# Eight-core four-layer kernel: first loads on two queues, norms in streams of their own, an early table load, half of the first turned weights copied by VectorE

### Which function is being tuned?

```python
# layer 0: attention over 256 columns, 8 heads of 64 channels
mu, var = mean(x), var(x)                        # over the whole sample
xn = (x - mu) * rsqrt(var + eps) * gamma + beta
q = Wq @ xn + bq;  k, v = split(Wkv @ context + bkv)
att = softmax(q.T @ k / 8)                       # 256 x 256 for each of the 8 heads
x = x + Wo @ (att @ v) + bo
# layer 1: RWKV-style time mixing (a scan over the 64 rows) and channel mixing
# layer 2: self attention, cross attention (16 heads each), MLP with gelu
# layer 3: a small cross attention with one head, scaled by alpha
```

### What does the change do?

- The load of the folded query weights (384 KB) and that of the column constants are issued by ScalarE's queue, at its start; before, SP issued both among its own.
- ScalarE runs an Exp on a two-element tile ahead of its wait for the constants, and so its table load comes there.
- Group 0's and group 1's means on TensorE, and both sample norms on VectorE, are generators of their own. In TensorE's new order the two means of group 0 stand right behind the first fold.
- Of the first 32 (sample, head) steps VectorE copies every second one's turned weights, ScalarE the others; before, VectorE copied every fourth. The later 32 stay as they were.
- The orders of all four engines are new.

```diff
-TURNED_BY_ACT = [i % 4 != 3 for i in range(len(HEADS))]
+TURNED_BY_ACT = [i % 2 == 0 if i < G_HEADS else i % 4 != 3 for i in range(len(HEADS))]
 TURNS = dict(
     tensor=(
-        (0, 5), (1, 3), (0, 1), (1, 1), (2, 2), (1, 1), (2, 1), (0, 1), (2, 1), (1, 2), (0, 1), (1, 1), (2, 1), (1, 1), (2, 1), (3, 2), (1, 1),
...
+        (0, 1), (6, 2), (0, 2), (1, 2), (6, 1), (1, 1), (0, 1), (6, 1), (1, 1), (2, 2), (1, 1), (2, 2), (1, 3), (2, 2), (1, 2), (2, 2), (3, 2),
...
     scalar=(
-        (0, 1), (1, 1), (2, 3), (0, 1), (2, 1), (3, 1), (2, 1), (3, 1), (2, 3), (1, 1), (3, 1), (1, 2), (2, 2), (3, 3), (2, 2), (3, 1), (2, 1),
...
+        (0, 1), (1, 1), (2, 3), (0, 1), (2, 2), (3, 1), (2, 3), (1, 1), (3, 1), (1, 2), (3, 1), (2, 2), (3, 1), (2, 4), (4, 1), (3, 2), (1, 1),
...
     vector=(
-        (0, 7), (1, 1), (2, 4), (3, 1), (2, 1), (3, 1), (2, 2), (3, 1), (2, 1), (1, 1), (0, 1), (1, 1), (4, 1), (3, 1), (1, 1), (0, 1), (2, 3),
...
+        (8, 5), (0, 2), (1, 1), (2, 2), (8, 1), (2, 1), (3, 1), (2, 2), (3, 1), (2, 1), (4, 1), (2, 2), (8, 1), (3, 1), (1, 1), (4, 1), (1, 2),
...
+        warm = sb("warm", PAIRS)
...
             samples(0, x_n, x, ld_x[0])
-            weights(fold_w[:, 0:N_QK], 0, N_QK, ld_qk)
             weights(wts[:, 0:N_WTS0 - N_FOLD], N_FOLD, N_WTS0, ld_id)
-            sp.dma_start(cols[:], cols_d).then_inc(ld_cols, 16)
             samples(0, c_n, ctx, ld_ctx[0])
...
# TensorE: out of l0_fold ...
-                for k in range(2):
-                    if k == 0:
-                        pe.wait_ge(ld_id, 16)
-                    pe.wait_ge(l0_stat, k + 1)
-                    mm(stats[0][:, 2 * k:2 * k + 2], w("mean64"), st0[:, :, 6 + k], start=True, stop=True).then_inc(l0_mean, 1)
-                    yield
...
# ... and into a generator of its own
+            def l0_means():
+                pe.wait_ge(ld_id, 16)
+                for g in range(NG):
+                    for k in range(2):
+                        pe.wait_ge(l0_stat, 2 * g + k + 1)
+                        mm(stats[g][:, 2 * k:2 * k + 2], w("mean64"), st0[:, :, 6 + k], start=True, stop=True).then_inc(l0_mean, 1)
+                        yield
...
# ScalarE
+            act.dma_start(fold_w[:, 0:N_QK], wts_d[:, 0:N_QK]).then_inc(ld_qk, 16)
+            act.dma_start(cols[:], cols_d).then_inc(ld_cols, 16)
+            act.wait_ge(const_p, 1)
+
+            A(warm[:], nhalf[:], ACT.Exp)
             act.wait_ge(ld_cols, 16)
-            act.wait_ge(const_p, 1)
...
# VectorE
+            def l0_norms():
+                yield from l0_norm(0)
+                yield from l0_norm(1)
+
             def l0_fold():
-                yield from l0_norm(0)
...
-                yield from l0_norm(1)
```

More of the change, by code:

```diff
@@ L122 @@
     scalar=(
[8 rows of a table removed]
[8 rows of a table added]
     ),
     gpsimd=(
-        (0, 1), (1, 7), (0, 1), (1, 29), (2, 1), (1, 3), (2, 2), (1, 1), (2, 1), (1, 2), (2, 1), (1, 5), (2, 1), (1, 17), (2, 1), (3, 7), (2, 6),
-        (3, 1), (2, 2), (3, 1), (2, 4), (3, 5), (2, 2), (3, 8),
+        (0, 1), (1, 6), (0, 1), (1, 30), (2, 1), (1, 2), (2, 1), (1, 1), (2, 1), (1, 1), (2, 3), (1, 24), (2, 1), (3, 7), (2, 6), (3, 1), (2, 2),
+        (3, 1), (2, 4), (3, 5), (2, 2), (3, 8),
     ),
     vector=(
[11 rows of a table removed]
[12 rows of a table added]
     ),
@@ L832, in main @@
                 yield from layer3(g)
-            in_turns((l0_fold(), l0_scores(), l0_turn(), l0_values(), main(0), main(1)), TURNS["tensor"])
+            in_turns((l0_fold(), l0_scores(), l0_turn(), l0_values(), main(0), main(1), l0_means()), TURNS["tensor"])
         @block.scalar
@@ L1475, in main @@
                 yield from layer3(g)
-            in_turns((l0_fold(), l0_copies(), l0_maxima(), l0_reciprocals(), l0_turned(), l0_residual(), main(0), main(1)), TURNS["vector"])
+            in_turns((l0_fold(), l0_copies(), l0_maxima(), l0_reciprocals(), l0_turned(), l0_residual(), main(0), main(1), l0_norms()), TURNS["vector"])
 def value_order():
```

### What did one profiled run look like?

The page is one execution under the profiler, slowest core; times in us unless marked ns, Lnnn a source line. Parts: engine busy times, 40 slices in busy tenths (PEclk is TensorE's granted clock), DMA queues, the critical chain, the costliest instruction groups (busy, mean ns, idle before and its releaser), DMA issues.

```text
span 363.5 us, 6454 instructions; the slowest of 8 cores (357.8 to 363.5 us)
## 1 busy us (share of the span) xinstructions
PE 309.0 (85%) x2430; PEld 222.3 (61%) x2430; DVE 220.3 (61%) x489; ACT 179.2 (49%) x487; POOL 121.2 (33%) x128
## 2 busy tenths in 40 slices
PE   1698999999689999989997799995887968797893
PEld 1575665765435767746545568882666746586681
DVE  1446654734447335958975456999877996484203
ACT  0366859767634676545492214444324634354342
POOL 5045446452407550260243052005013752260200
PEclk9999999999959999999999699999699999999998
DMA  6998910000000000000000000000000000000001
GB/s 146 276 311 228 311 41 1 3 2 0 2 0 1 3 0 2 0 2 0 3 0 3 0 0 2 0 2 2 0 3 0 2 3 2 0 2 2 0 0 60
DMA packets 6511, 12.82 MB, mean 35 GB/s; under 512 B 3408, under 2 KB 5584, under 8 KB 5968
## 3 DMA queue, kind: packets, MB, share of 16 engines
q1 hardware_dynamic: 6480, 12.40, 12.2%
HBM read 11.87 MB, written 0.52 MB: 34 GB/s over the span
## 4 chain that ended last, share of the span: by engine, by line
PE 60%; DVE 17%; ACT 11%; issue 8%; POOL 2%; DMA 2%; SPq 0%; DVEq 0%; ACTq 0%; POOLq 0%
PE psum L478 8%; PE psum L519 7%; PE psum L536 7%; PE psum L501 6%; ACT p L885 5%; PE psum L790 4%; PE psum L797 4%; PE psum L542 4%; DVE av L1346 3%; PE psum L484 2%; PE psum L472 2%; PE psum L644 2%; PE psum L759 2%; DVE nm L1238 2%; DMA fold_w<-in_wts_dram 2%
## 5 line engine op out<-in xcount | busy, mean ns | idle before, releaser
L1084 POOL TENSOR_TENSOR p<-p,rs 128x512 f32<-128x512 f32 x64 | 65.6, 1045 | 106.3 <-DVE rs L1246 106.1
L885 ACT ACTIVATE p<-psum,nm 128x256 f32<-128x256 f32 x128 | 59.4, 479 | 28.8 <-DVE nm L1238 25.3
L1238 DVE TENSOR_REDUCE nm<-psum 128x2 f32<-128x512 f32 x64 | 41.9, 682 | 29.4 <-PE psum L478 26.6
L501 PE MATMUL psum<-wts,p 128*128 128x128 f32 x256 | 40.4, 285 | 3.9 <-ACT pt L842 3.1
L478 PE MATMUL psum<-c_n,q 64*128 64x256 f32 x128 | 37.7, 422 | 4.1 <-ACT q L867 2.4
L501 PEld LDWEIGHTS psum<-wts,p 128*128 128x128 f32 x256 | 27.8, 142 | 21.4 <-issue 13.2
L842 ACT ACTIVATE pt<-psum 128x512 f32<-128x512 f32 x48 | 28.3, 601 | 20.6 <-PE psum L501 20.4
L478 PE MATMUL psum<-c_w,q 64*128 64x256 f32 x128 | 37.6, 423 | 0.3 <-ACT p L885 0.3
L519 PE MATMUL psum<-pt,v 128*64 128x256 f32 x256 | 32.7, 388 | 0.5 <-DVE pt L1255 0.5
L478 PEld LDWEIGHTS psum<-c_n,q 64*128 64x128 f32 x128 | 23.1, 198 | 8.6 <-issue 3.1
L885 ACT ACTIVATION_READ_ACCUMULATOR p<-psum,nm 128x1 f32 x128 | 26.9, 210 | 0.0
(11 more groups left out here) (203 smaller groups left out, 617.0 us busy)
## 6 DMA issues: line engine op xcount, KB each, us to landing
wts<-in_wts_dram SPq DMA_DIRECT2D x1, 3072.0 KB, 19.5
wts<-in_wts_dram SPq DMA_DIRECT2D x1, 2240.0 KB, 16.7
wts<-in_wts_dram SPq DMA_DIRECT2D x1, 1664.0 KB, 9.2
wts<-in_wts_dram SPq DMA_DIRECT2D x1, 1536.0 KB, 10.1
fold_w<-in_wts_dram SPq DMA_DIRECT2D x2, 384.0 KB, 5.8
x_n<-in_x_dram SPq DMA_DIRECT2D x4, 128.0 KB, 4.6
c_n<-in_ctx_dram SPq DMA_DIRECT2D x4, 128.0 KB, 5.1
c_w<-in_ctx_dram SPq DMA_DIRECT2D x4, 128.0 KB, 5.2
```

The lines of the kernel that those rows point to most:

```text
L501: last = tr(turn_bank(i)[:, kt * C + qt * P:kt * C + (qt + 1) * P], p0[:, i % 4, qt, kt * P:(kt + 1) * P], ident)
L885: last = A(p0[:, i % 4, qt, :], use_banks(u)[e][:, qt * C:(qt + 1) * C], ACT.Exp, bias=nm0[:, i % 8, qt:qt + 1], accum_out=rs0[:, i % 8, q ...
L1084: GT(p, p, rs0[:, i % 8].unsqueeze(2).to_broadcast([P, 2, C]), ALU.mult).then_inc(l0_div, 1)
L1238: V.tensor_reduce(nm0[:, i % 8, :], two(use_banks(u)[e]), AX, ALU.max, negate=True).then_inc(l0_max, 1)
```

### How fast was the old version?

| | |
|---|---|
| time, median of 3 | 365.13 us (363.07 to 365.53) |
| the profiled execution's own time | 365.37 us |
| its span on the slowest core (of 8: 357.8 to 363.5) | 363.5 us |
| TensorE matmul busy | 309.0 us (85%), 2430 instructions |
| VectorE busy | 220.3 us (61%) |
| ScalarE busy | 179.2 us (49%) |
| GpSimd busy | 121.2 us (33%) |
| chain that ended last, by engine | PE 60%, DVE 17%, ACT 11%, issue 8%, POOL 2%, DMA 2% |

### What was expected?

It took a serial chain to bound the start, then TensorE, with ScalarE setting the pace from 20 to 30 us. 2.8 + 1 = 3.8 us off 365.1 gave 361.3 us, range 358.0 to 364.6.

### What happened to the run time?

New time over old: 0.9671, so faster.

| | before | after |
|---|---|---|
| time, median | 365.33 us (363.07 to 365.59) | 353.02 us (352.49 to 360.20) |
| ratio to before | | 0.9671, 95% interval 0.9622 to 0.9721 |
| profiled execution, its span | 365.37, 363.5 us | 352.49, 350.7 us |
| spans of the eight cores | 357.8 to 363.5 us | 346.3 to 350.7 us |
| TensorE busy in the span | 309.0 us (85%) | 307.1 us (88%) |

The kernel is 12.3 us faster. TensorE's work did not shrink (2430 matmuls in both); 12.8 us of span went, of which 10.9 us were TensorE's idle time (363.5 - 309.0 = 54.5, 350.7 - 307.1 = 43.6) and 1.9 us its busy time. The mean of the eight cores' spans fell as much, from 360.7 to 348.2 us. The 360.20 us execution had two cores of one die at a lower granted clock (0.944 and 0.949), and executions of that kind are left out of every ratio here.

The account below looks back on a forecast made before the run.

Parts of the forecast that it names:

- The start: Up to the first query product: earlier query weights and means ahead of the bias fold bring it about 2.5 to 3 us earlier.
- the 1.5 to 2 us that I took: At the start: how much earlier the folded query weights land when issued some 1.4 us earlier on a second queue.
- this load: At the start: loads of contexts and value weights, their fold now ahead of the first query, limit the gain, not undo it.
- A lead of TensorE lasted to the end: Behind the start: TensorE stays busy, so the earlier start should last to the end of the kernel.
- The early table load: At the start: off the path to the first query product, as ScalarE sat idle then; no gain counted.
- The copies: From 20 to 60 us: eight of the first group's 24 copies leave ScalarE, 4.8 us of its work, 1 us gained.
- the strongest way to the slower side: VectorE's extra copies delay maxima, new orders make TensorE wait: 4 us back, 1.5 more in later stages, 367 us.
- The new orders behind that I take as neutral.: Orders of the steps behind the start and the copies' stretch: taken as neutral, no gain or loss in the sum.
- The argument that there was little to gain: From 20 to 60 us: TensorE has just 2.5 us of idle time in these 40 us, of which 1 us was taken.

### Why was the prediction wrong: it called the new orders neutral?

The main cause of the 12.3 us is the new order of all engines' steps in the second half of layer 0, where group 1's attention (sample pairs 2 and 3) is woven with group 0's layer 1. With the new start and the new orders only from there on (old copies, old early orders) the kernel ran at 0.9744 of the time of before; with the new start alone at 0.9945. The difference is 7.3 us. It is TensorE's idle time: 6.5 + 2.9 us between the ends of pairs 1 and 3 before, 2.3 + 0.5 after, with nearly the same matmuls (638 and 641 on record), and on each of the eight cores 9.3 to 9.8 us before and 2.8 after.

Point by point:

- **The start (query weights from ScalarE's queue, means ahead of the bias fold): 2.8 us forecast, 2.0 us measured.** The mechanism held. The weights landed at 4.3 us instead of 7.7 on the slowest cores, and 2.9 us earlier in the mean of the eight, more than the 1.5 to 2 us that I took. But the first product came only from 15.19 to 13.25 us: the fold that needs the value weights now stands ahead of it, and those landed at 11.74. I had named this load as a limit and not sized it. A lead of TensorE lasted to the end, as forecast: the kernel with the new start alone has its old waits, each about 2 us earlier. The Trainium skill ("DMA: Bandwidth & Descriptors", section "Issuing engines are not separate DMA queues") says that issuing from several engines saves only the sequencer's issuing time, usually small. Here the load was issued 1.4 us earlier and was also quicker from issue to landing: some 4.8 to 7.3 us over the eight cores as third in SP's queue, 3.5 to 4.9 us as first in ScalarE's. No run issued it first in SP's queue, so whether the second queue or only the place ahead of the samples' loads made it quicker isn't shown.
- **The early table load was forecast off the path**, and the traces agree: its 1.28 us stand at 1.63 us, where ScalarE is idle, and TensorE's first query product waits for the norm before and for a bias fold after, in neither for ScalarE. No run has it alone.
- **The copies (eight of turned weights from ScalarE to VectorE), 1 us forecast.** Wrong as a term of its own. Moved alone in the old orders, they cost about 3 us (1.0027 against 0.9945), since they delayed VectorE's maxima: the exponentials waited 16.5 us for these instead of 11.1. With nothing but these copies put back on ScalarE the changed kernel took 356.04 us, and TensorE was idle 2.3 us longer up to the end of pair 1, the end of group 0's attention, so inside the new orders the move gains about that. The new orders of pairs 0 and 1 without the move gain nothing in idle time (4.5 to 5.2 us over the eight cores, against 4.4 to 5.7 with the new start alone). Only the two together pay, 2.1 to 2.7 us by the ratios. The mechanism that I gave as the strongest way to the slower side, extra copies that delay the maxima, is real; the new orders had dissolved it.
- **"The new orders behind that I take as neutral."** This is the step that failed, and by 7 us and more. The argument that there was little to gain came from windows that end at 60 us, where TensorE was idle 2.5 us in 40; it left out the later stretch, from the end of pair 1 to the end of pair 3, which had 9.4 us of idle time in 105. Of these, 8.8 us are 13 waits of up to 1.7 us, each for a step that stood at its place too early or whose input stood too late on another engine. One of the largest went over three engines: a reciprocal behind the norm on VectorE, two divisions ahead of a 0.7 us power on GpSimd, and TensorE 1.53 us at the transposes. Nothing in the diff names it; it shows only in the windows and the list of waits.
- **The clock isn't the cause.** The mean granted clock over the eight cores was 0.976 before and 0.975 after, while the mean of their spans fell by 12.5 us. On the slowest core the record grants 0.93 in pair 2 before and 1.00 after, and TensorE's busy time there fell by 3.3 us with it, but its idle time fell by 4.2 us by itself, and by 4.6 (6.9 to 2.3) on the four cores that were granted 1.00 there in both kernels. The kernel with the new start alone lost its time in the same waits with 0.97.

### What carries over to other kernels?

A table of orders in a diff is a change of its own: before calling it neutral, add up the waits of the engine that sets the pace over the whole span that the table covers; that sum is roughly what an order can give at most. Here it was 54.5 us in all, of which 10.9 went, and 9.4 us in the stretch that paid most, of which 6.6 went. Moving work to the emptier engine is only free if its order keeps what others wait for ahead of it: the same eight copies cost 3 us in one order and gained about 2.3 us in another.

### What did the runs show of the hardware?

At the start TensorE's pace does not follow the record of its granted clock. Score matmuls of the kernel after (start us, us) on core 6:

```profile
23.85 0.63 PE L476 MATMUL psum<-c_n,q 64*128 64x256 f32 x1
24.28 0.63 PE L476 MATMUL psum<-c_n,q 64*128 64x256 f32 x1
```

and in the same stretch on core 7:

```profile
23.96 0.38 PE L476 MATMUL psum<-c_n,q 64*128 64x256 f32 x1
24.18 0.38 PE L476 MATMUL psum<-c_n,q 64*128 64x256 f32 x1
```

The next one starts 0.43 us later on core 6 and 0.22 us later on core 7: the half and the full rate, 1.2 and 2.4 GHz. The window of core 6 has TensorE busy throughout and a granted clock of 1.00 (the figure behind POOL's):

```profile
20.00:28.00 8.00, 8.00 (x44) 6.35 (x44) 3.53 (x8) 5.40 (x23) 4.08 (x4) 1.00 0.88 294
```

Ahead of it TensorE had stood idle 7.7 of the first 13.2 us. The last score at the half rate started at 18.7 to 20.3 us on six cores and at 27.2 and 27.8 on cores 5 and 6, whose spans are the longest (350.2 and 350.7 us, the others 346.3 to 348.2). So some 3 us of the slowest core's time hang on when a core comes to full pace, and two kernels compared by their slowest cores can differ by it. The program doesn't decide it: a kernel with the same steps up to the end of pair 1 had two cores early (by 19.6 us) and six late (23.9 to 30.1 us). The Trainium skill ("TensorE: Matmul & The Clock Gate", "Part 1: The HAM clock gate") says that the half rate is the default which activity releases, and warns that the trace's events of it have been seen to be unreliable. The trace agrees with both: a slow start everywhere, and a record of 1.00 over matmuls at half rate.

Later in the run the record shows a lower granted clock behind long waits. The slowest core before (first two lines) and after (last line):

```profile
80.00:100.00 20.00, 16.73 (x120) 10.30 (x118) 9.08 (x23) 13.23 (x43) 7.71 (x8) 0.96 0.00 1
100.00:120.00 20.00, 18.29 (x99) 9.45 (x98) 11.15 (x25) 8.01 (x25) 8.41 (x8) 0.78 0.00 0
100.00:120.00 20.00, 20.00 (x137) 14.14 (x136) 11.03 (x24) 11.50 (x37) 12.41 (x12) 1.00 0.01 1
```

Before, TensorE was busy 0.47 of the 2 us from 96 to 98, and the granted clock was 0.50, the half rate, from 100 to 108 us. The mean granted clock of pair 2 was below 1.00 on 13 of the 32 cores of the four kernels with the old order there (the kernel before, the new start alone, the new orders only up to pair 1, the copies alone), and on none of the 32 cores of the four with the new order there. Over the whole span the changed kernel has no higher clock than the kernel before (0.975 and 0.976), as it is granted less behind pair 3 (on the slowest cores 0.94 against 0.95).

In pairs 0 and 1 neither the copies' move nor the early orders gain without the other, but each was run without the other only in an order made for the other; what orders made for the one alone would give stays open.
